# Attention and quantised MLP on eight cores: seed row, V projection, decode steps, scale load and product halves moved to other places in their engines' orders

## The chip, the cores and the metric

The kernel runs on the 8 cores of one Trainium2 chip. Each core takes one batch element of (256, 512) and runs the same program; nothing is exchanged between cores. The metric is the device time of one execution on the slowest core, in microseconds (us).

## The reference

```python
Q, K, V = (proj(Wq), proj(Wk), proj(Wv))          # x: (8, 256, 512), 16 heads of 16
att = jnp.einsum('bhqd,bhkd->bhqk', Q, K) * (1.0 / math.sqrt(Dh))
att = att + b[0]
m = mask[:, None, None, :]
att = att * m + (1.0 - m) * NEG_INF
att = jax.nn.softmax(att, axis=-1)
y = jnp.einsum('bhqk,bhkd->bhqd', att, V)
y = y.transpose(0, 2, 1, 3).reshape(B, T, C).transpose(0, 2, 1)   # (8, 256, 512)
...
Wg, Wu, Wd = (dequant_nvfp4(w, s) for ...)        # 4-bit codes times a scale per block of 32
gate = jnp.einsum('th,nh->tn', xt, Wg)            # h = 512, n = 4096
up = jnp.einsum('th,nh->tn', xt, Wu)
gelu = jnp.tanh(0.7978845608028654 * (gate + 0.044715 * gate ** 3)) * gate * 0.5 + gate * 0.5
out = jnp.einsum('tn,hn->th', gelu * up, Wd)
return x + out
```

## The kernel before, in words

Every engine runs a list of instructions written out by hand, in order; semaphores tie the lists together. Full precision is had from pairs of float16 parts, a high one made by ScalarE (`qk_high`, `w_high`, `x_high`, `max_high`, `inter_high`) and a low one by VectorE (`qk_low`, `w_low`, `x_low`, `max_low`, `inter_low`), so most products on TensorE come three times.

*The front.* TensorE runs 17 filler matmuls (WARM), projects Q and K of the first eight heads, runs 14 fillers (HOLD) and one more (KEEP), and projects V around them. Meanwhile the parts of Q and K are copied by DMA into `q_stack` and `k_stack`, in which every head also has rows for mask, bias and maximum. The rows of mask and bias ("seeds") go through DRAM: VectorE and ScalarE write them, GpSimd sends them out (L369) and back into `k_stack` (L376). GpSimd also sends K's low part (L255). The first tile waits for all of it.

*Attention.* The heads come in 8 duos (`DUOS`), two duos make a quad. For each duo TensorE makes 8 score tiles only for their maxima (`max_tile`, L745), VectorE reduces each to a column (`reduce_tile`, L605), TensorE transposes the eight columns (`transpose_maxima`, L757), and the result, split in two parts (L453, L609), goes by two small DMAs into `q_stack` (L460, semaphore `max_in`). The duo's scores (`score_half`, L769) then come with the maximum already subtracted, and ScalarE takes the exponentials (L470). `product_v` (L791) multiplies by V, in halves, at places that the tables `between` and `behind` give: key (duo parity, step), value (quad offset, step, half). A finished quad is copied by ScalarE (`copy_av`), transposed by TensorE (`transpose_y`, L813), normalised by VectorE (`normalise`, L616, L619) and split by GpSimd (`split_y`, L402, L404); ScalarE and VectorE split the last one (L520, L667). y_f has one buffer, so a normalise waits for the split before it. The tiles run 14 (TILES + AHEAD) ahead of the scores, in two PSUM banks.

*Weights.* The 16 pairs of 256 MLP rows are decoded by VectorE (`decode(n)`: L571, L573, L577), converted by ScalarE (`codes(n)`, L448; for pair 2 by VectorE, L585) and multiplied by their scales (L594 on VectorE, L395 on GpSimd for pairs 0 and 1: four multiplies, in the order half, half, split_y(0), half, split_y(1), half, split_y(2)). The scale halves come by SP (L288), each of the first four loads behind a `maxima_landed`.

*MLP.* For each pair TensorE runs `gate_or_up` twice (L882 to L884) and, one pair later, `down` (L896 to L898), which waits for `in_lo` (L681), made of `inter` (L675) and `in_hi` (L531). Pairs 0 and 1 run on the first 128 rows of y before the last quad is ready, and on the last 128 after it (`last_lo_s`).

## Time and profile before

| what | us |
|---|---|
| median of 3 runs | 209.09 |
| lowest, highest | 208.86, 209.28 |
| the profiled execution, its own time | 208.77 |
| its span, slowest core (5) | 206.9 |
| spans of the eight cores | 204.9 to 206.9 |
| TensorE, VectorE, ScalarE, GpSimd busy on core 5 | 197.6, 162.2, 111.5, 45.6 |

The span runs from a core's first instruction to its last. In the chain that ended last TensorE has 84% of the span, VectorE 11%, DMA 2%. A busy share is a mean over the front, attention and the MLP, which have different limits.

### The profile page before, as it was taken

What the parts mean: (1) busy time and instruction counts of PE and PEld (TensorE: products, weight loads), DVE (VectorE), ACT (ScalarE), POOL (GpSimd) and SP (SyncE); (2) the same over time, 40 slices, a digit from 0 to 9 for tenths busy, and PEclk for the clock granted to TensorE, in tenths of its full rate; (3) what the DMA queues carried; (4) which work ended last, traced back from release to release, by engine and by line L of the source; (5) the groups of instructions that cost most, each with busy time, mean ns of one, the idle gap of its engine ahead of it and who ended that gap; (6) DMA issues with size and microseconds to landing.
All of it is one profiled execution on the core that took longest, in us unless ns stands there. A gap on an engine that the chain in (4) does not pass through costs nothing.

```text
span 206.9 us, 4090 instructions; the slowest of 8 cores (204.9 to 206.9 us)
## 1 busy us (share of the span) xinstructions
PE 197.6 (95%) x1701; PEld 130.6 (63%) x1701; DVE 162.2 (78%) x213; ACT 111.5 (54%) x111; POOL 45.6 (22%) x31
## 2 busy tenths in 40 slices
PE   8999798979999999999999999999999999999994
PEld 2444242212323358987878878878878878878872
DVE  6699979876898799869889978878878878845222
ACT  3777668775696971585743752742742743611120
POOL 6430089138299962000000000000000000000000
PEclk9999999996999999999999999999999999999999
DMA  6737040330221387160854672483573572400002
GB/s 137 203 92 226 16 143 2 156 78 1 79 77 32 86 200 184 41 189 1 191 144 93 149 189 79 117 188 59 136 177 70 140 152 46 109 0 3 0 0 101
DMA packets 10566, 21.14 MB, mean 102 GB/s; under 512 B 1603, under 2 KB 5507, under 8 KB 10548
## 3 DMA queue, kind: packets, MB, share of 16 engines
q1 hardware_dynamic: 9792, 19.73, 38.4%
q0 software_dynamic: 432, 0.99, 1.4%
q8 instruction: 13, 0.21, 0.4%
q10 hardware_dynamic: 324, 0.17, 0.3%
q14 instruction: 5, 0.04, 0.1%
HBM read 17.96 MB, written 1.32 MB: 93 GB/s over the span
## 4 chain that ended last, share of the span: by engine, by line
PE 84%; DVE 11%; DMA 2%; ACT 1%; issue 1%; ACTq 0%
PE psum L882 14%; PE psum L883 13%; PE psum L884 13%; PE psum L791 7%; DVE maxima L605 7%; PE psum L897 7%; PE psum L898 7%; PE psum L896 7%; PE psum L745 6%; PE psum L819 3%; DMA q_stack<-max_rows 2%; PE psum L769 1%; PE psum L710 1%; PE psum L813 1%; DVE code L577 1%
## 5 line engine op out<-in xcount | busy, mean ns | idle before, releaser
L882 PE MATMUL psum<-y_hi,w_ring 128*128 128x256 f16 (+1 forms) x288 | 72.1, 261 | 0.3 <-issue 0.3
L884 PE MATMUL psum<-y_hi,w_ring 128*128 128x256 f16 (+1 forms) x288 | 72.0, 261 | 0.0
L883 PE MATMUL psum<-y_lo,w_ring 128*128 128x256 f16 (+1 forms) x288 | 72.0, 261 | 0.0
L594 DVE TENSOR_TENSOR w_ring<-code,scale_in 128x3072 f16<-128x3072 f16 x28 | 47.9, 1751 | 0.0
L605 DVE TENSOR_REDUCE maxima<-psum 128x1 f32<-128x512 f32 x64 | 41.1, 683 | 6.6 <-PE psum L745 6.4
L448 ACT CAST code<-code 128x3072 f16<-128x3072 fp8e4 x15 | 41.2, 2747 | 0.0
L470 ACT ACTIVATE p_exp<-psum,any_scale 128x1024 f32<-128x1024 f32 x32 | 35.2, 1118 | 10.3 <-PE psum L769 9.5
L531 ACT CAST in_hi<-inter 128x512 f16<-128x512 f32 x16 | 9.9, 618 | 43.0 <-DVE inter L675 43.0
L882 PEld LDWEIGHTS psum<-y_hi,w_ring 128*128 128x128 f16 x288 | 28.2, 98 | 3.8 <-issue 1.3
L883 PEld LDWEIGHTS psum<-y_lo,w_ring 128*128 128x128 f16 x288 | 28.2, 98 | 2.6
L884 PEld LDWEIGHTS psum<-y_hi,w_ring 128*128 128x128 f16 x288 | 28.2, 98 | 2.5
L896 PE MATMUL psum<-w_ring,in_hi 128*128 128x256 f16 (+1 forms) x96 | 29.6, 308 | 0.0
L897 PE MATMUL psum<-w_ring,in_hi 128*128 128x256 f16 (+1 forms) x96 | 29.6, 308 | 0.0
L898 PE MATMUL psum<-w_ring,in_lo 128*128 128x256 f16 (+1 forms) x96 | 29.6, 308 | 0.0
L745 PE MATMUL psum<-k_stack,q_stack 64*128 64x512 f16 x64 | 23.4, 392 | 3.8 <-DVE maxima L605 3.2
L395 POOL TENSOR_TENSOR w_ring<-code,scale_in 128x3072 f16<-128x3072 f16 x4 | 24.1, 6036 | 12.2 <-DMA scale_in<-scale_halves 12.1
L769 PE MATMUL psum<-q_stack,k_stack 64*128 64x512 f16 x64 | 22.3, 392 | 1.6 <-DMA q_stack<-max_rows 1.3
L675 DVE SCALAR_TENSOR_TENSOR inter<-psum,gelu 128x512 f32<-128x512 f32 x16 | 11.0, 690 | 15.9 <-PE psum L884 10.4
L791 PE MATMUL psum<-p_exp,v_rows 128*32 128x256 f32 x256 | 20.1, 401 | 0.0
L525 ACT ACTIVATE gelu<-psum 128x512 f32<-128x512 f32 x16 | 9.5, 596 | 19.4 <-PE psum L884 19.4
L681 DVE TENSOR_TENSOR in_lo<-inter,in_hi 128x512 f16<-128x512 f32 x16 | 11.1, 692 | 10.9 <-ACT in_hi L531 10.9
L745 PEld LDWEIGHTS psum<-k_stack,q_stack 64*128 64x128 f16 x64 | 5.7, 93 | 21.6 <-DVE maxima L605 15.2
(83 smaller groups left out, 179.7 us busy)
## 6 DMA issues: line engine op xcount, KB each, us to landing
scale_in<-scale_halves SPq DMA_DIRECT2D x32, 384.0 KB, 4.7
nibbles<-packed SPq DMA_DIRECT2D x16, 192.0 KB, 5.1
w_ring<-scales SPq DMA_DIRECT2D x1, 768.0 KB, 5.1
scale_halves<-w_ring POOLq DMA_DIRECT2D x1, 768.0 KB, 3.8
x_in<-x SPq DMA_DIRECT2D x2, 256.0 KB, 4.4
w_proj<-w_qkv SPq DMA_DIRECT2D x1, 384.0 KB, 6.3
k_stack<-qk_parts SPq DMA_DIRECT2D x3, 128.0 KB, 2.1
q_stack<-qk_parts SPq DMA_DIRECT2D x3, 128.0 KB, 2.1
```

Of the source, the lines that this page charges most:

```text
L448: nc.scalar.copy(code_16[:, n % 2], code_8[:, n % 2].bitcast(f8)).then_inc(code_s, 1)
L470: nc.scalar.activation(p_exp[:, k, :, i], psum[:, 2 * (k % 2):2 * (k % 2) + 2, :], ACT.Exp, scale=any_scale[:, :]).then_inc(exp_done, 1)
L594: nc.vector.tensor_tensor(w_ring[:, n % RING, a], code_16[:, n % 2], scale_in[:, n % 2, a].unsqueeze(1).broadcast_to([P, 2, COLS]), ALU.mu ...
L605: nc.vector.reduce_max(maxima[:, d % 2, column:column + 1], psum[:, 4 + n % 2, :], AX.X).then_inc(max_red, 1)
L745: nc.tensor.matmul(psum[:, 4 + n % 2, :], q_stack[rows, d, t * P:(t + 1) * P], k_stack[rows, d, :], start=True, stop=True).then_inc(max_mm, 1)
L791: last = nc.tensor.matmul(p_av[r:r + 32, queries], v_rows[:, k, head_of(g, e, i), :], p_exp[:, k, e, i, queries], start=(k == 0 and half = ...
L882: nc.tensor.matmul(dst, w_hi, y_hi[:, k, rows], start=(k == 0), stop=False)
L883: nc.tensor.matmul(dst, w_hi, y_lo[:, k, rows], start=False, stop=False)
L884: last = nc.tensor.matmul(dst, w_lo, y_hi[:, k, rows], start=False, stop=(k == TT - 1))
L896: nc.tensor.matmul(dst, v_hi, w_hi, start=(p == 0 and uu == 0), stop=False)
L897: nc.tensor.matmul(dst, v_hi, w_lo, start=False, stop=False)
L898: last = nc.tensor.matmul(dst, v_lo, w_hi, start=False, stop=(p == PAIRS - 1 and uu == 1))
```

## The change

It moves work; two small operations change engines or place, and fillers go. On SP, the weights of V for the first heads signal on their own (`rest_in`), those of the other heads on `unit_in`, and the first scale half waits for `maxima_landed(3)`. On GpSimd, the seed rows are sent before the identity matrix is built, and K's seeds before K's low part. On ScalarE, the seed row of the low part of the bias is gone; `w_high(0, 2, 3)` comes before Q and K's high parts; `codes(1)` behind `qk_high(3)`; `v_part(1)` and `copy_av` later. On VectorE, that seed row comes behind `bias_lo`, `decode(1)` behind tile 1, `decode(3)` behind `weights(2)`, `normalise` between two reductions. On TensorE, V comes right behind Q and K, then 9 fillers; the second V projection goes in four parts behind tiles 8 to 11; the product halves are spread otherwise; ten fillers in attention go; `transpose_y` comes a step, at the end a tile, earlier.

```diff
-HOLD = 14
+HOLD = 8
...
-            for u, first in ((0, 2), (1, 0)):
-                sp.dma_start(w_proj[:, u, first:3], w_qkv[:, u, first:3]).then_inc(rest_in, 16)
+            sp.dma_start(w_proj[:, 0, 2:3], w_qkv[:, 0, 2:3]).then_inc(rest_in, 16)
+            sp.dma_start(w_proj[:, 1], w_qkv[:, 1]).then_inc(unit_in, 16)
...
             sp.wait_ge(scale_out, 16)
+            maxima_landed(3)
             load_scales(0, (0,))
...
-            act.wait_ge(bias_lo_s, 1)
-            nc.scalar.activation(seed[:, 3, :], ones_row, ACT.Copy, scale=bias_lo[:, :]).then_inc(seed_set, 1)
+            act.wait_ge(rest_in, 16)
+            w_high(0, 2, 3)
...
-                    if k == AV_STEP and d % 2 == 0 and d > 0:
+                    if k == 0 and d % 2 == 1 and d > 1:
                         copy_av(d // 2 - 1)
+                    if (d, k) == (0, 2):
+                        v_part(1)
...
+            nc.vector.reduce_max(any_key[:, :], mask_row[:, :], AX.X).then_inc(any_set, 1)
...
+            dve.wait_ge(bias_lo_s, 1)
+            nc.vector.tensor_scalar(seed[:, 3, :], ones_row, bias_lo[:, :], None, ALU.mult).then_inc(seed_set, 1)
             w_low(0, 0, 0, 2)
...
+                    if k == Y_STEP + 1 and d % 2 == 1 and d > 1:
+                        normalise(d // 2 - 1)
+                    for n in tiles[1:2]:
+                        reduce_tile(n)
...
-            between = {(0, 0): (-1, 2, 0), (0, 1): (-1, 2, 1), (0, 2): (-1, 3, 0), (1, 2): (0, 0, 1), (1, 3): (0, 1, 0)}
-            behind = {(0, 2): (-1, 3, 1), (1, 1): (0, 0, 0), (1, 3): (0, 1, 1)}
+            between = {(0, 0): (-1, 1, 1), (0, 1): (-1, 2, 0), (0, 2): (-1, 3, 0), (0, 3): (-1, 3, 1),
+                       (1, 2): (0, 0, 1), (1, 3): (0, 1, 0)}
+            behind = {(0, 1): (-1, 2, 1), (1, 1): (0, 0, 0)}
...
+                if m in (2, 5, 6):
+                    nc.tensor.matmul(psum[0:1, 0, :], one, one.broadcast_to([P, T]), start=True, stop=True)
...
-                        nc.tensor.matmul(psum[0:1, 6, :], one, one.broadcast_to([P, T]), start=True, stop=True)
-                if m == (TILES + AHEAD) // 2 - 1:
-                    for t in range(TT):
-                        project_v(1, t)
+                        project_v(1, at)
...
-                    if d == 0 or (d % 2, k) not in between:
+                    if d == 0 and k > 0:
                         nc.tensor.matmul(psum[0:1, 2 * (k % 2), :], one, one.broadcast_to([P, T]), start=True, stop=True)
```

Three places in the engines' orders. First VectorE at the end of attention and the start of the MLP, before (L571, L573, L577 are decode, L585 a conversion, L616 and L619 normalise, L594 weights, L675 `inter`):

```order
L585 CAST code<-code 128x3072
L616 RECIPROCAL y_rec<-psum 128x16
L619 TENSOR_TENSOR y_f<-psum,y_rec 128x256
L571 TENSOR_SCALAR nibbles<-nibbles 128x384
L573 TENSOR_SCALAR code_size<-nibbles 128x768
L577 SCALAR_TENSOR_TENSOR code<-nibbles,code_size 128x768
L616 RECIPROCAL y_rec<-psum 128x16
L619 TENSOR_TENSOR y_f<-psum,y_rec 128x256
L667 TENSOR_TENSOR y_lo<-y_f,y_hi 128x4x2x32
L594 TENSOR_TENSOR w_ring<-code,scale_in 128x3072 x2
L675 SCALAR_TENSOR_TENSOR inter<-psum,gelu 128x512
```

and of the changed kernel:

```order
L587 CAST code<-code 128x3072
L618 RECIPROCAL y_rec<-psum 128x16
L621 TENSOR_TENSOR y_f<-psum,y_rec 128x256
L618 RECIPROCAL y_rec<-psum 128x16
L621 TENSOR_TENSOR y_f<-psum,y_rec 128x256
L674 TENSOR_TENSOR y_lo<-y_f,y_hi 128x4x2x32
L596 TENSOR_TENSOR w_ring<-code,scale_in 128x3072 x2
L573 TENSOR_SCALAR nibbles<-nibbles 128x384
L575 TENSOR_SCALAR code_size<-nibbles 128x768
L579 SCALAR_TENSOR_TENSOR code<-nibbles,code_size 128x768
L682 SCALAR_TENSOR_TENSOR inter<-psum,gelu 128x512
```

The three rows of decode(3) stood between the two normalises; now they stand between weights(2) and `inter`.

Second, VectorE around the first tile, before (L563 is `w_low`, L605 a tile's reduction, L609 `max_low`):

```order
L563 SCALAR_TENSOR_TENSOR w_ring<-w_proj,w_ring 128x256
L563 SCALAR_TENSOR_TENSOR w_ring<-w_proj,w_ring 128x3x256
L571 TENSOR_SCALAR nibbles<-nibbles 128x384
L573 TENSOR_SCALAR code_size<-nibbles 128x768
L577 SCALAR_TENSOR_TENSOR code<-nibbles,code_size 128x768
L605 TENSOR_REDUCE maxima<-psum 128x1 x9
L609 SCALAR_TENSOR_TENSOR max_rows<-psum,max_rows 8x128
```

and of the changed kernel:

```order
L565 SCALAR_TENSOR_TENSOR w_ring<-w_proj,w_ring 128x3x256
L607 TENSOR_REDUCE maxima<-psum 128x1 x2
L573 TENSOR_SCALAR nibbles<-nibbles 128x384
L575 TENSOR_SCALAR code_size<-nibbles 128x768
L579 SCALAR_TENSOR_TENSOR code<-nibbles,code_size 128x768
L607 TENSOR_REDUCE maxima<-psum 128x1 x7
L611 SCALAR_TENSOR_TENSOR max_rows<-psum,max_rows 8x128
```

The three rows of decode(1) stood before the first reduction; now two reductions are ahead of them. `w_low` of V's weights has gone up, ahead of Q and K's low parts.

Third, GpSimd in the front, before (`seed_rows` is the DRAM copy of the seeds):

```order
L353 MEMSET seed 1x256 x2
L358 DMA q_stack<-seed_rows 3x8x512 x2
L360 MEMSET ident 128x128
L362 ISA
L362 AFFINE_SELECT ident<-ident 128x128
L369 DMA seed_rows<-seed 16x1x160
L255 DMA k_stack<-qk_parts 32x2x512
L376 DMA k_stack<-seed_rows 5x8x512 x2
```

and of the changed kernel:

```order
L355 MEMSET seed 1x256 x2
L360 DMA q_stack<-seed_rows 3x8x512 x2
L366 DMA seed_rows<-seed 16x1x160
L367 MEMSET ident 128x128
L369 ISA
L369 AFFINE_SELECT ident<-ident 128x128
L376 DMA k_stack<-seed_rows 5x8x512 x2
L256 DMA k_stack<-qk_parts 32x2x512
```

The transfer of the seed rows is ahead of the identity matrix, and K's seeds are ahead of K's low part.

## Rows read from the trace of the kernel before

**Rows 1.** Cores: span and mean granted clock

```profile
core 2: 206.1 us, clock 0.999
...
core 5: 206.9 us, clock 0.992
...
core 7: 204.9 us, clock 0.999
```

**Rows 2.** Timeline, core 5: start us, us, engine, line, operation [idle before, releaser]

```profile
8.79 0.54 POOL L369 DMA_DIRECT2D seed_rows<-seed  x1 [1.26 <-ACT seed L486]
...
10.34 3.21 PE L827 MATMUL psum<-const-bfloat16-1.0 128*1 128x512 bf16 x14
...
11.02 1.20 POOL L376 DMA_DIRECT2D k_stack<-seed_rows  x2
...
14.13 0.35 DVE L571 TENSOR_SCALAR nibbles<-nibbles 128x384 uint32<-128x384 uint32 x1
...
15.29 0.34 SPq L309 DMA_DIRECT2D w_ring<-scales  x1
...
15.55 0.39 PE L745 MATMUL psum<-k_stack,q_stack 64*128 64x512 f16 x2 [0.26 <-DMA k_stack<-seed_rows]
...
15.99 2.48 DVE L605 TENSOR_REDUCE maxima<-psum 128x1 f32<-128x512 f32 x4
```

**Rows 3.** Timeline of SP's queue, core 1: start us, us

```profile
13.58 0.34 SPq L309 DMA_DIRECT2D w_ring<-scales  x1
```

**Rows 4.** Chain that ended last, core 5: start us, us, what

```profile
36.01 0.57 PE psum L791 x8
...
42.26 3.61 DMA q_stack<-max_rows
```

**Rows 5.** Timeline, core 5, attention: maxima transposes, scale loads, GpSimd's multiplies

```profile
29.28 0.27 PE L757 MATMUL psum<-ident,maxima 128*8 128x128 f32 x1
...
40.72 18.86 SPq L288 DMA_DIRECT2D scale_in<-scale_halves  x3
...
40.72 0.27 PE L757 MATMUL psum<-ident,maxima 128*8 128x128 f32 x1
...
44.87 5.99 POOL L395 TENSOR_TENSOR w_ring<-code,scale_in 128x3072 f16<-128x3072 f16 x1 [7.38 <-DMA scale_in<-scale_halves]
...
55.57 6.01 POOL L395 TENSOR_TENSOR w_ring<-code,scale_in 128x3072 f16<-128x3072 f16 x1 [4.72 <-DMA scale_in<-scale_halves]
...
55.95 0.27 PE L757 MATMUL psum<-ident,maxima 128*8 128x128 f32 x1
...
59.06 5.97 SPq L288 DMA_DIRECT2D scale_in<-scale_halves  x2
...
62.80 6.02 POOL L395 TENSOR_TENSOR w_ring<-code,scale_in 128x3072 f16<-128x3072 f16 x1
```

**Rows 6.** Timeline, core 5, into the MLP: VectorE, then TensorE

```profile
79.41 0.42 DVE L619 TENSOR_TENSOR y_f<-psum,y_rec 128x256 f32<-128x256 f32 x1
...
82.31 0.42 DVE L619 TENSOR_TENSOR y_f<-psum,y_rec 128x256 f32<-128x256 f32 x1
...
89.09 0.38 PE L896 MATMUL psum<-w_ring,in_hi 128*128 128x512 f16 x1
```

**Rows 7.** Timeline, core 7: GpSimd, VectorE, TensorE

```profile
54.31 6.01 POOL L395 TENSOR_TENSOR w_ring<-code,scale_in 128x3072 f16<-128x3072 f16 x1 [3.07 <-DMA scale_in<-scale_halves]
...
69.64 7.47 DVE L585 CAST code<-code 128x3072 f16<-128x3072 fp8e4 x1
...
87.00 0.38 PE L896 MATMUL psum<-w_ring,in_hi 128*128 128x512 f16 x1
```

**Rows 8.** Core 1: stretches (us; busy and count by engine; granted clock), then the timeline

```profile
23.00:24.00 1.00, 0.09 (x1) 0.09 (x1) 1.00 (x3) 0.40 (x1) 0.00 (x0) 1.00 0.01 2
...
27.00:28.00 1.00, 1.00 (x12) 1.00 (x11) 0.03 (x1) 0.00 (x0) 1.00 (x1) 0.50 0.68 237
...
30.90 0.27 PE L757 MATMUL psum<-ident,maxima 128*8 128x128 f32 x1
```

More of the change, by code:

```diff
@@ L133, in build @@
         rest_in = sem("rest_in")
+        unit_in = sem("unit_in")
         mask_row_in = sem("mask_row_in")
@@ L269, in step_tiles @@
             return [n for n in range(first, first + 2) if n < TILES * DUOS]
-        Y_STEP, AV_STEP, MAX_STEP = 3, 3, 1
+        Y_STEP, MAX_STEP = 2, 1
         first_slots, last_slots, all_slots = slice(0, 1), slice(1, 2), slice(0, 2)
@@ L359, in _ @@
                     [SEEDS_Q, SLOTS, T])).then_inc(seed_q_in, 16)
-            nc.gpsimd.memset(ident[:, :], 0.0).then_inc(ident_in, 1)
-            pool.wait_ge(ident_in, 1)
-            nc.gpsimd.affine_select(out=ident[:, :], in_=ident[:, :], compare_op=ALU.not_equal, fill=1.0, base=0,
-                                    pattern=[[-1, P]], channel_multiplier=1).then_inc(ident_in, 1)
             wait_apart(pool, pool_spare, seed_fixed, 3)
@@ L369, in _ @@
             pool.dma_start(seed_dram[0:5], seed[:, 0:5, :].rearrange("b r t -> b (r t)")).then_inc(seed_k_out, 16)
-            pool.wait_ge(qk_lo_s, qk_count(0, 1))
+            nc.gpsimd.memset(ident[:, :], 0.0).then_inc(ident_in, 1)
+            pool.wait_ge(ident_in, 1)
+            nc.gpsimd.affine_select(out=ident[:, :], in_=ident[:, :], compare_op=ALU.not_equal, fill=1.0, base=0,
+                                    pattern=[[-1, P]], channel_multiplier=1).then_inc(ident_in, 1)
             wait_apart(pool, pool_spare, k_fixed, 1)
-            fill(pool, 1, 1, 0, first_slots, k_low_in)
             pool.wait_ge(seed_k_out, 16)
@@ L377, in _ @@
                     [SEEDS_K, SLOTS, T])).then_inc(seed_k_in, 16)
+            pool.wait_ge(qk_lo_s, qk_count(0, 1))
+            fill(pool, 1, 1, 0, first_slots, k_low_in)
             wait_apart(pool, pool_spare, scale_big, 2)
@@ L492, in _ @@
             fill(act, 0, 0, 0, first_slots, first_in)
-            act.wait_ge(rest_in, 32)
-            w_high(0, 2, 3)
+            act.wait_ge(unit_in, 16)
             w_high(1, 0, 3)
-            codes(0)
             act.wait_ge(v_fixed, 2)
             v_part(0)
+            codes(0)
+            qk_high(3)
             codes(1)
-            qk_high(3)
             qk_high(4)
@@ L634, in _ @@
             x_low(1)
-            nc.vector.reduce_max(any_key[:, :], mask_row[:, :], AX.X).then_inc(any_set, 1)
+            w_low(1, 0, 2, 3)
             qk_low(0)
@@ L641, in _ @@
             decode(0)
-            w_low(1, 0, 2, 3)
             w_low(2, 1, 0, 3)
-            decode(1)
             for n in range(TILES + AHEAD):
                 reduce_tile(n)
+                if n == 1:
+                    decode(1)
                 if n == TILES:
@@ L653, in _ @@
                 for k in range(TT):
-                    for n in step_tiles(d, k):
+                    tiles = step_tiles(d, k)
+                    for n in tiles[0:1]:
+                        reduce_tile(n)
+                    if k == Y_STEP + 1 and d % 2 == 1 and d > 1:
+                        normalise(d // 2 - 1)
+                    for n in tiles[1:2]:
                         reduce_tile(n)
@@ L657, in _ @@
                         max_low(d + 1)
-                    if k == Y_STEP and d % 2 == 1 and d > 1:
-                        normalise(d // 2 - 1)
                 if d == DUOS - 2:
@@ L662, in _ @@
                     vector_codes(2)
-            decode(3)
             normalise(QUADS - 1)
@@ L684, in _ @@
             weights(2)
+            decode(3)
             for p in range(PAIRS):
@@ L825, in _ @@
             nc.tensor.matmul(psum[:, 6, 0:1], ones_row[:, 0:P], any_key[:, :], start=True, stop=True).then_inc(any_mm, 1)
-            for n in range(HOLD):
-                nc.tensor.matmul(psum[0:1, 4, :], one, one.broadcast_to([P, T]), start=True, stop=True)
             pe.wait_ge(proj_lo_s, 2)
@@ L830, in _ @@
                 project_v(0, t)
-            for n in range(KEEP):
+            for n in range(HOLD + KEEP):
                 last = nc.tensor.matmul(psum[0:1, 4, :], one, one.broadcast_to([P, T]), start=True, stop=True)
@@ L848, in _ @@
                     elif n < 3 * TT:
-                        nc.tensor.matmul(psum[0:1, 6, :], one, one.broadcast_to([P, T]), start=True, stop=True)
-                if m == (TILES + AHEAD) // 2 - 1:
-                    for t in range(TT):
-                        project_v(1, t)
+                        project_v(1, at)
+                    elif n == 3 * TT:
+                        nc.tensor.matmul(psum[0:1, 0, :], one, one.broadcast_to([P, T]), start=True, stop=True)
             for d in range(DUOS - 1):
@@ L922, in _ @@
             gate_or_up(0, 1, first_rows, (0,))
+            transpose_y(g)
             gate_or_up(0, 1, first_rows, (1,))
-            gate_or_up(1, 0, first_rows, (0,))
-            transpose_y(g)
-            gate_or_up(1, 0, first_rows, (1,))
+            gate_or_up(1, 0, first_rows)
             gate_or_up(1, 1, first_rows)
```

1 line of the change is left out of this document (removed).

## The prediction

> **What bounds the kernel now.** I read the cores first [rows 1]: 204.9 us on core 7, 206.9 on core 5, the slowest. Then I asked where that spread comes from, and marked one point in each core: the start of the first down matmul (L896), called D. On core 5 it is 89.09 and the span ends 117.8 later; on core 7 it is 87.00 and the end is 117.9 later [rows 1, 6, 7]. What follows D is the same everywhere, a TensorE without gaps; the time is decided by when D comes.
>
> Backwards from D, three chains follow each other.
>
> *The tail chain, VectorE.* The third normalise ends in y_f (L619) at 79.41 on core 5; decode(3) follows, the last normalise's y_f is at 82.31, and D is 9.68 after the first of these [rows 6]. Ahead of them VectorE stands in decode(2): on core 7 its last step, the cast L585, begins at 69.64 and takes 7.47 [rows 7], until GpSimd's fourth multiply is over. So VectorE's tail hangs on GpSimd.
>
> *The GpSimd chain.* Four multiplies (L395) of 6.0 us with two splits of y between them: 44.87, 55.57, 62.80 and one more [rows 5]. From the second multiply to D: 33.52 on core 5, 32.69 on core 7 [rows 5 to 7]. The first multiply ends at 50.86, the second starts at 55.57: it waits for a scale half that SP sends only when duo 4's maxima have landed. That 4.7 us gap is the only slack in this chain.
>
> *The attention chain up to duo 3's maxima.* The transposes of maxima (L757) mark the duos: 29.28 for duo 1, 40.72 for duo 3 [rows 5]. TensorE's first tile is at 15.55 [rows 2]. Duo 3's maxima take 3.61 us from VectorE's last piece to landing [rows 4], because the first scale load leaves at 40.72 too, at the instant of the transpose [rows 5]. Undisturbed, a transpose's maxima have landed 3.11 later (55.95 to 59.06, the next held load [rows 5]); here it took 5.2.
>
> **The change, part by part.**
>
> *Held load and GpSimd.* The first half now leaves when duo 3's maxima have landed: transpose(3) + 3.11. It took 4.15 from issue to multiply (40.72 to 44.87 [rows 5]); so the first multiply starts at transpose(3) + 7.26 and, 6.07 long, ends at + 13.3. The second half's load follows duo 4's landing, about 5.3 + 3.1 + 4.2 = 12.6 after transpose(3): no longer late. Before, on core 5, the second multiply came 14.85 after transpose(3) (55.57 - 40.72); now 13.3, a gain of 1.5. The wait for the slow landing disappears as well, but it feeds attention behind duo 3, which no longer decides: see below.
>
> *Attention rebalanced* (product halves moved, y transposed a step earlier, av_sb copied a step later, ten fillers less). A product half costs TensorE 0.57 [rows 4]. VectorE needs 8 x 0.6 + 0.3 = 5.1 per duo (four reductions in 2.48 [rows 2]). Between the transposes of duos 1 and 3, 11.44 apart, one half (0.57) goes out of a stretch in which TensorE is the slower: -0.55. What is won behind transpose(3) meets the GpSimd chain: TensorE would reach the first gate tile about 25.8 after transpose(3), yet it needs GpSimd's second split at about 13.3 + 6.0 + 1.2 + 6.0 + 1.2 = 27.7. I price it at nothing; its cover is this wait of some 2 us. Were GpSimd faster, it would be worth 1 to 2 us.
>
> *The front.* The seed row moves from ScalarE (GpSimd's transfer waited on it to 8.79 [rows 2]) to VectorE, so that transfer can leave sooner, by the 1.26 that GpSimd idled and by the identity matrix, now behind it: 1.5 to 2 us. The seeds of K, issued from 11.02 to 12.22, then leave before K's low part, by my estimate at 10 to 11, and land 1 to 2 us sooner; K's low part leaves up to 0.6 later, still ahead of the old 12.2. TensorE has V behind Q and K, and 9 fillers for 15: 6 x 0.22 (14 in 3.21 from 10.34 on [rows 2]) less, so it is ready at 13.9 instead of about 15.2. The third condition is Q and K, whose landing SP shows: 15.29 on core 5 [rows 2], 13.58 on core 1 [rows 3]; nobody issues these earlier. So the first tile lies between 13.9 (all landed) and 15.55 (Q as late as on core 5). I take 14.7, since the transfers it competes with are spread out. Gain 0.85, bounds 0 and 1.65.
>
> decode(1) costs VectorE 1.86 (14.13 to the first reduction at 15.99 [rows 2]) and goes behind tile 1. Before, VectorE took 13.29 from 15.99 to transpose(1) at 29.28 for 16 reductions, two Q/K low parts and one maxima part: 9.6 + 1.2 + 0.3 = 11.1, so 2.2 idle. Now 12.95 of work; V's second half in pieces, not in one block, removes about half of the idleness, but TensorE itself stands 1.4 us at tile 4 and VectorE twice some 0.3: 13.9, that is +0.6 (bounds -0.3 and +1.9).
>
> *The tail.* decode(3), from between the normalises to behind weights(2) and still ahead of inter(0). The last y_f no longer waits 2.90 for it (79.41 to 82.31) but for GpSimd's third split, 1.22 alone (62.80 - 55.57 - 6.01), and the first y_f's own end, some 0.5: about 1.70, so -1.20. Behind weights(2) nothing covers the 1.86: +1.86. Net +0.66, in full, as VectorE decides D. Transposing y a tile earlier, and av_sb, cost nothing: TensorE would have D by its own work 0.6 sooner. If VectorE should not decide, D is bounded by that, -0.6. SP's load_packed(5) waits for decode(3) and holds load_scales(4); both are used some 10 us later.
>
> *decode(2).* On core 7 its first three steps were through before the fourth multiply; D came 32.69 after the second one, against 33.52. With attention ahead of GpSimd all cores start decode(2) early: -0.83 on core 5. The Trainium skill, "SBUF — State Buffer" (Summary: rules for kernel authors), says that a VectorE operation in a two-port mode, or with two SBUF inputs, fully blocks beside a GpSimd one until the first has finished. By that rule each step not yet begun when a multiply starts waits its 6 us; the row of L585 (7.47) agrees, and packed codes that land late would put core 5's 0.83 back.
>
> **Sum for core 5.** First tile 14.7; + 0.44 to the first reduction; + 13.9: transpose(1) at 29.05; + 11.44 - 0.55: transpose(3) at 39.95; + 13.3: second multiply at 53.3 (was 55.57); + 32.69 + 0.66: D at 86.65 (was 89.09); + 117.8: 204.45, 2.4 less. The cores without a clock fall ended between 204.9 and 206.1 [rows 1], so the slowest of eight may stand 0.5 above this sum: span 205.0. The profiled execution's time is 208.77 for a span of 206.9, 1.87 outside; the median of the runs is 209.09, 0.3 higher. 205.0 + 1.87 + 0.3 = **207.2 us**, 0.9% faster.
>
> **The rivals.**
> 1. *One clock fall remains (207.7 to 208.7).* On core 1 the granted clock was 0.50, 1.2 GHz, at 27 us, after TensorE had been busy 0.09 us in the one from 23 to 24; transpose(1) came at 30.90, core 5's at 29.28 [rows 5, 8]: about 1.5 us. For: TensorE's stand at tile 4 while decode(1) runs, and fewer fillers. Against: V in pieces. One core is enough to set the time, but need not be the slowest: 207.2 - 0.5 + 1.5 = 208.2.
> 2. *The front gives nothing (208.0 to 208.6).* Q's transfers land at 15.3 to 15.6 as on core 5, and decode(1) is then dear. 207.2 + 0.85 = 208.1. For: nothing issues them earlier. Against: core 1's 13.58.
> 3. *The tail isn't bound by VectorE (206.1 to 206.6).* Then +0.66 is not paid, and the earlier split pays 0.6.
> 4. *Slower: the clock falls twice on one core ahead of transpose(3)*, at tile 4 and again in duos 0 and 1 where the fillers are gone: 2 x 1.5 on 207.2 is 210.2. It decides against the change from 2.3 us of such loss on, since everything there moves D one to one: GpSimd no longer has the 4.7 us gap that swallowed part of it (core 1: transpose(1) 1.6 later than core 5's, span no longer).
> 5. *The change does nothing*: the second multiply still comes 14 or more behind transpose(3), because the held load itself starts the chain later. 208.8 to 209.4.
>
> **How the numbers follow.** Forecast (206.6 to 207.7) 0.40; rival 1 0.19; rival 2 0.14; rival 3 0.08; rival 4 0.08; rival 5 0.11. This kernel's measurement tells 0.2%, 0.4 us, from no change. Faster: the first four, less 0.01 at their upper end, 0.80; same: rival 5 and a mild rival 4, 0.12; slower 0.08. The range runs from 206.1 (the front's 13.9, or rival 3) to 208.9 (rivals 1 and 2 together).
>
> **What the changed profile would show.** First tile near 14.7, GpSimd's seed transfer near 7; transpose(3) near 40.0 and its maxima landed 3.1 later, the first scale load leaving just then; the second multiply right behind the first, 13.3 after transpose(3); TensorE idle about 2 us before the first gate tile; D 33.35 after the second multiply, with decode(3) between weights(2) and inter(0), and TensorE waiting for in_lo at D. The forecast is wrong if the first tile stays at 15.5, if the granted clock falls to 0.5 before transpose(3), or if GpSimd still waits for the second half.

## The result, and the profile after

The changed kernel takes 209.9 us (median of 4 runs), the kernel before 209.06 (median of 6): the ratio is 1.0049, 95% interval 1.0029 to 1.0068. It is slower, by 1.0 us; forecast were 207.2. Two further runs of the changed kernel, at 227 and 229 us (with them the median is 210.29), and a few of later kernels fell into a disturbance in which the granted clock of a whole die is lower; they are left out everywhere else.

The profiled execution took 209.84 us for a span of 208.0. Its cores, from the view of spans and clocks (to be held against [rows 1]):

```profile
core 0: 206.1 us, clock 1.000
core 1: 206.2 us, clock 1.000
core 2: 205.5 us, clock 1.000
core 3: 206.4 us, clock 1.000
core 4: 205.8 us, clock 1.000
core 5: 205.5 us, clock 1.000
core 6: 206.7 us, clock 0.992
core 7: 208.0 us, clock 0.984
```

Two things are to be seen: six cores without a clock fall lie at 205.5 to 206.4, no earlier than their like before, and the time is that of one core that had a long one. Every execution records spans and clocks of its eight cores, so this can be counted. I call a core record with a mean granted clock under 0.9955 one with a fall. The kernel before, over 110 undisturbed executions: 34% of the records without a fall, mean 205.2 us; 63% at about 0.992, mean 206.7; only 3% lower. The changed kernel, over 4: 50% without, mean 206.0; 22% at about 0.992, mean 206.7; 28% at about 0.984, mean 207.9. The slowest of eight is 207.4 on average before and 208.25 after, and the time is 1.8 above it in both. So a core without a fall is 0.8 slower than before; the falls are rarer but longer, and what they add to the slowest of eight is the same 2.2 before and after (207.4 against 205.2, 208.25 against 206.0).

Here and below, "first tile" is the start of TensorE's first score tile, transpose(n) that of the transpose of duo n's maxima, and D, as in the prediction, that of the first down matmul.

The front on core 5, from the timeline, the answer to [rows 2] (columns: start, duration, engine, line, operation, tiles, idle before and what ended it):

```profile
6.78 0.54 POOL L366 DMA_DIRECT2D seed_rows<-seed  x1 [0.17 <-issue]
11.01 1.32 POOL L376 DMA_DIRECT2D k_stack<-seed_rows  x2 [2.82 <-DMA seed_rows<-seed]
11.52 2.12 PE L839 MATMUL psum<-const-bfloat16-1.0 128*1 128x512 bf16 x9
12.31 0.57 POOL L256 DMA_DIRECT2D k_stack<-qk_parts  x1
13.14 0.34 SPq L310 DMA_DIRECT2D w_ring<-scales  x1
15.05 0.39 PE L753 MATMUL psum<-k_stack,q_stack 64*128 64x512 f16 x2 [1.41 <-DMA k_stack<-qk_parts]
15.46 1.29 DVE L607 TENSOR_REDUCE maxima<-psum 128x1 f32<-128x512 f32 x2 [1.96 <-PE psum L753]
```

The seed rows leave 2.0 us earlier than in [rows 2], and K's seeds are issued at 11.01 as before (11.02): the transfer now takes 4.2 us from issue to landing. K's low part queues behind them, at 12.31 where it was 10.44, is the last to land, and TensorE stands 1.41 us idle ahead of the first tile. On core 7 that idle has a sequel, in the view of busy time by stretch:

```profile
core 7: us, PE busy (x) PEld busy (x) DVE busy (x) ACT busy (x) POOL busy (x), PEclk, DMA share, GB/s
14.00:15.00 1.00, 0.44 (x2) 0.00 (x0) 0.37 (x1) 1.00 (x1) 0.00 (x0) 1.00 0.21 69
15.00:16.00 1.00, 0.00 (x0) 0.00 (x0) 0.00 (x0) 1.00 (x1) 0.00 (x0) 1.00 0.03 12
...
17.00:18.00 1.00, 0.99 (x5) 0.21 (x3) 1.00 (x3) 0.00 (x0) 0.00 (x0) 0.67 0.43 61
18.00:20.00 2.00, 1.90 (x7) 0.74 (x6) 1.93 (x4) 0.06 (x1) 0.00 (x0) 0.50 0.96 329
...
22.00:24.00 2.00, 2.00 (x10) 0.91 (x10) 0.71 (x2) 1.18 (x1) 0.00 (x0) 0.50 0.04 6
24.00:25.00 1.00, 1.00 (x7) 0.55 (x6) 1.00 (x2) 0.13 (x1) 0.00 (x0) 0.91 0.00 0
```

TensorE does nothing from 15 to 16, and from 17.7 to 24.1 the granted clock is 0.50, 1.2 GHz. Six projection matmuls (L726) take 1.46 us at 18.44, where the six before the fall took 0.83, and transpose(0) comes at 25.65, 9.5 behind the first tile; on core 5 it comes 8.0 behind it (23.05).

The rest of core 5, again the timeline, the answer to [rows 5] and [rows 6]:

```profile
29.52 0.27 PE L765 MATMUL psum<-ident,maxima 128*8 128x128 f32 x1
...
40.70 0.27 PE L765 MATMUL psum<-ident,maxima 128*8 128x128 f32 x1
...
43.88 13.04 SPq L289 DMA_DIRECT2D scale_in<-scale_halves  x3
...
48.07 12.16 POOL L397 TENSOR_TENSOR w_ring<-code,scale_in 128x3072 f16<-128x3072 f16 x2 [9.24 <-DMA scale_in<-scale_halves]
...
69.56 7.46 DVE L587 CAST code<-code 128x3072 f16<-128x3072 fp8e4 x1
...
87.51 0.39 PE L904 MATMUL psum<-w_ring,in_hi 128*128 128x512 f16 x1 [0.38 <-DVE in_lo L688]
```

The held load leaves 3.2 behind transpose(3), GpSimd multiplies twice without a gap, and TensorE waits for in_lo at D, as forecast. D is 87.51, the end 118.0 later.

### The profile page after: what moved, and what is told of

Its sections match the earlier page's. It is cut to its first block, busy times and chain, and to the rows that moved or that the text cites. A ratio compares the mean times of both kernels' runs of the same rounds, so it can differ in the third digit from the quotient of the medians.

```text
span 208.0 us, 4059 instructions; the slowest of 8 cores (205.5 to 208.0 us)
## 1 busy us (share of the span) xinstructions
PE 195.0 (94%) x1685; PEld 129.9 (62%) x1685; DVE 163.1 (78%) x214; ACT 110.1 (53%) x110; POOL 46.2 (22%) x31
## 4 chain that ended last, share of the span: by engine, by line
PE 65%; DVE 18%; DMA 8%; issue 4%; POOL 1%; ACT 1%; POOLq 0%; SPq 0%; DVEq 0%
PE psum L892 12%; PE psum L890 12%; PE psum L891 12%; DVE maxima L607 9%; PE psum L904 7%; PE psum L906 7%; PE psum L905 7%; PE psum L753 5%; DMA seed_rows<-seed 4%; PE psum L799 3%; DVE code L587 3%; DMA nibbles<-packed 2%; DVE w_ring L596 2%; DMA k_stack<-qk_parts 2%; DVE code L579 1%
## 5 line engine op out<-in xcount | busy, mean ns | idle before, releaser
L753 PE MATMUL psum<-k_stack,q_stack 64*128 64x512 f16 x64 | 24.4, 406 | 6.0 <-DVE maxima L607 3.7
L397 POOL TENSOR_TENSOR w_ring<-code,scale_in 128x3072 f16<-128x3072 f16 x4 | 24.7, 6187 | 9.4 <-DMA scale_in<-scale_halves 9.3
L682 DVE SCALAR_TENSOR_TENSOR inter<-psum,gelu 128x512 f32<-128x512 f32 x16 | 11.0, 689 | 15.8 <-PE psum L892 10.3
L799 PE MATMUL psum<-p_exp,v_rows 128*32 128x256 f32 x256 | 19.4, 389 | 0.3 <-ACT p_exp L472 0.2
```

Of the source, the lines that this page charges most:

```text
L753: nc.tensor.matmul(psum[:, 4 + n % 2, :], q_stack[rows, d, t * P:(t + 1) * P], k_stack[rows, d, :], start=True, stop=True).then_inc(max_mm, 1)
L799: last = nc.tensor.matmul(p_av[r:r + 32, queries], v_rows[:, k, head_of(g, e, i), :], p_exp[:, k, e, i, queries], start=(k == 0 and half = ...
```

## The experiments

All were timed beside the kernel before, e8, e9, e14 and e16 over 4 or 5 executions each (32 to 40 core records), the others over 9 to 12. "Records with a fall" and "without" are counted as above. The parts of the change are: *front* (seed row, queue order, early V, 9 fillers), *decode(1)* behind tile 1, *pieces* (V's second half among tiles 8 to 11), *held load*, *attention*, and *decode(3)*.

| run | parts of the change in it | ratio to before (95%) | span of cores without a fall | records with a fall |
|---|---|---|---|---|
| changed | all | 1.0049 (1.0029, 1.0068) | 206.0 | 50% |
| e1 | all, K's low part first | 1.0063 (1.0034, 1.0092) | 206.5 | 67% |
| e2 | all, 15 fillers | 1.0072 (1.0043, 1.0100) | 206.6 | 58% |
| e3 | all but decode(3) | 1.0081 (1.0050, 1.0112) | 205.9 | 72% |
| e4 | all, decode(3) later still | 1.0046 (1.0017, 1.0074) | 206.1 | 79% |
| e5 | held load | 1.0017 (1.0003, 1.0030) | 205.3 | 44% |
| e6 | held load, attention | 1.0007 (0.9992, 1.0022) | 204.9 | 48% |
| e7 | all but decode(1) | 1.0058 (1.0032, 1.0085) | 205.1 | 47% |
| e8 | front, decode(1), pieces | 1.0165 (1.0143, 1.0188) | 207.0 | 84% |
| e9 | pieces, held load, attention | 0.9890 (0.9870, 0.9910) | 204.3 | 0% |
| e10 | all but the front | 1.0011 (0.9996, 1.0026) | 205.9 | 46% |
| e11 | e9 + seed row and queue order | 0.9908 (0.9878, 0.9939) | 204.6 | 5% |
| e12 | e9 + early V, 9 fillers | 0.9930 (0.9900, 0.9961) | 203.8 | 18% |
| e13 | e7 with 15 fillers | 0.9939 (0.9917, 0.9961) | 205.0 | 5% |
| e14 | e9 + decode(3) | 0.9914 (0.9892, 0.9936) | 204.9 | 0% |
| e15 | e9 + decode(1) | 0.9989 (0.9970, 1.0008) | 205.3 | 47% |
| e16 | e12 with 13 fillers | 0.9879 (0.9857, 0.9902) | 204.1 | 0% |

**First set: one thing undone or moved in the changed kernel.**

e1:
```diff
 wait_apart(pool, pool_spare, k_fixed, 1)
+pool.wait_ge(qk_lo_s, qk_count(0, 1))
+fill(pool, 1, 1, 0, first_slots, k_low_in)
 pool.wait_ge(seed_k_out, 16)
...
-pool.wait_ge(qk_lo_s, qk_count(0, 1))
-fill(pool, 1, 1, 0, first_slots, k_low_in)
```


> The changed kernel with one thing undone: GpSimd issues K's low part ahead of K's seeds again, as the kernel before does; the seed rows' own transfer stays ahead of the identity matrix. Theory A (the front): K's low part lands last and TensorE stands idle ahead of the first tile, and the granted clock falls behind that idle. Then here K's low part leaves near 10.4 us instead of 12.0 to 12.8, the seeds near 11.1 to 12.3, the first tile comes at 14.0 to 14.7 on most cores (changed kernel: 15.05 to 16.15), fewer cores show 0.50 near 18 us, and the time is 0.99 to 0.998 of the kernel before, 1 to 2 us below the changed one. Rival B (the tail alone costs): the first tile comes earlier, but the ratio stays above 1.0. Rival D (the seeds are then the last to land): the first tile stays at 15.0 or later, ratio 1.002 to 1.007.

On core 5 GpSimd issues K's low part at 10.75 and the seeds to 12.60; the first tile comes at 15.62, having waited 1.73 us for the seeds. Rival D held, in the first tile and in the ratio (1.0063, inside its range): of these two transfers the one issued last lands last, and their order is no cure.

e2:
```diff
-HOLD = 8
+HOLD = 14
```


> The changed kernel with 15 fillers instead of 9 behind V in the front. Theory C (too few fillers leave TensorE idle ahead of the first tile and that lets the granted clock fall): the first tile stays within 0.2 us of the changed kernel's, since it waits for K's low part and not for TensorE, no core shows a granted clock of 0.50 between 17 and 24 us, and the time is 0.5 to 1.5 us below the changed kernel's, ratio to the kernel before 0.997 to 1.001. Rival (the falls have nothing to do with that idle): clocks as in the changed kernel, ratio 1.003 to 1.007.

Not what theory C said: the share with a fall doesn't shrink, though those at 0.9875 or below go from 28 to 14%. Nor does the first tile stay: it comes at 15.95 on the mean of eight cores, 15.39 in the changed kernel, and on four of them TensorE is still in its own work and fillers up to it. Something else lets the clock fall; the later runs name it.

e3:
```diff
+decode(3)
 normalise(QUADS - 1)
...
 weights(2)
-decode(3)
```


> The changed kernel with decode(3) put back ahead of the last normalise. The prediction priced its move at +0.66. If so, the first down matmul comes 32.7 behind GpSimd's second multiply (33.37 in the changed kernel), and the time is 0.5 to 0.7 us below the changed kernel's: ratio 1.000 to 1.003. If VectorE doesn't decide that point, TensorE comes there no earlier and the ratio stays at 1.004 to 1.006. Theory A says that even then it isn't faster than the kernel before, as the front is unchanged.

e4:
```diff
 weights(2)
-decode(3)
 for p in range(PAIRS):
     if p > 0:
         inter_low(p - 1)
+    if p == 1:
+        decode(3)
```


> The changed kernel with decode(3) behind the low part of pair 0's intermediate, so that the first down matmul doesn't wait for it. TensorE waited 0.38 for VectorE at that matmul in the changed kernel, so no more than 0.4 us is to be had if TensorE's own work comes next: 33.0 behind the second multiply, ratio 1.002 to 1.004. If decode(3) delays GELU of pair 1 and with it TensorE one pair later, the 0.4 is given back behind the first down matmul and the stretch from there to the end grows from 118.0 to 118.4 or more: ratio 1.004 to 1.007.

In both, D comes 32.80 to 32.83 behind the second multiply on every core, instead of 33.34 to 33.38: 0.54 less, and the stretch from D to the end doesn't grow (core 1 of e4: 87.96 to 205.8, 117.8). The two agree because TensorE's own work comes next at 32.8. Both expectations missed the ratio or the size: e3's 1.0081 lies above its range, and e4 gained more than 0.4 at D. The ratios don't show the 0.54, since the falls scatter by more: the front drew worse here, with a first tile at 16.28 (e3) and 16.12 (e4) on the mean of eight cores against 15.39 in the changed kernel's profile.

**Second set: parts apart.** e5 adds one line to the kernel before:
```diff
 sp.wait_ge(scale_out, 16)
+maxima_landed(3)
 load_scales(0, (0,))
```


> The kernel before with one edit: the first scale load waits for duo 3's maxima. Theory E (the sum was made on the one core whose landing was slow): on the cores of the kernel before without that disturbance the second multiply came 13.6 to 14.3 behind transpose(3), here it comes 13.3 to 13.9 behind it, a gain of about 0.3 us, ratio 0.998 to 1.001. The prediction's own step says 1.5 us: ratio 0.993 to 0.996. Rival (the held load starts GpSimd's chain later than it helps): the first multiply comes 7.4 or more behind transpose(3), the second 14 or more, ratio 1.001 to 1.003.

The second multiply comes 13.2 to 13.8 behind transpose(3), and the ratio is a hair above 1. Cores without a fall gain nothing (205.3, 205.2 before); those with one lie at 207.3 where they were 206.7. The gap in GpSimd's chain had been swallowing part of a fall: before, the second multiply came only 12.5 and 13.0 behind a late transpose(3) on cores 1 and 3, here 13.2 to 13.8 on all. It is gone. Core 2 shows the fall which this kernel and the one before share:

```profile
23.00:24.00 1.00, 0.08 (x1) 0.00 (x0) 1.00 (x3) 0.21 (x1) 0.00 (x0) 1.00 0.06 18
...
26.00:27.00 1.00, 1.00 (x14) 0.80 (x14) 1.00 (x2) 0.65 (x1) 0.27 (x1) 0.88 0.70 242
27.00:28.00 1.00, 1.00 (x12) 1.00 (x11) 0.03 (x1) 0.00 (x0) 1.00 (x1) 0.50 0.49 166
```

e6 takes the attention's tables, Y_STEP, av_sb's copy, the fillers of the duos and the tail's transpose_y from the change as well:
```diff
-        Y_STEP, AV_STEP, MAX_STEP = 3, 3, 1
+        Y_STEP, MAX_STEP = 2, 1
...
-                    if d == 0 or (d % 2, k) not in between:
+                    if d == 0 and k > 0:
```


> The kernel before with the held load and the rebalanced attention (product halves, y and av_sb copies, normalise, fillers of the duos, order of the first gate and up tiles), but with its own front, tile stage and tail. If GpSimd's chain bounds, the attention adds only its shorter stretch ahead of transpose(3), 0.3 to 0.5 us: ratio 0.996 to 0.999. If fewer fillers in the duos cause the granted clock to fall, more cores than in the kernel before (4% of them at a mean clock of 0.9875 or below) show it here, and the ratio is above 1.001. Theory A/E together expect no such increase, as the falls of the changed kernel lie ahead of transpose(0).

Cores without a fall gain 0.3, and the fillers taken out of the duos bring no more falls: 48% with one, 44% in e5, 66% before. The ratio, 1.0007, is above the 0.996 to 0.999 expected, as the cores with a fall lie at 207.4 without the gap, 206.7 with it.

e7:
```diff
+decode(1)
 for n in range(TILES + AHEAD):
     reduce_tile(n)
-    if n == 1:
-        decode(1)
```


> The changed kernel with decode(1) back ahead of the first tile. Theory F (decode(1) behind tile 1 makes TensorE stand 1.3 us at tile 3, costs time in the tile stage and lets the granted clock fall there): from the first tile to transpose(0) 6.2 to 6.5 us instead of 8.0, at transpose(1) 0 to 0.6 us gained if VectorE is not late at the first tile, few cores below 0.9875, and the time 1 to 1.5 us below the changed kernel's: ratio 0.996 to 1.000. Rival (the falls come from the idle ahead of the first tile): the share of cores below 0.9875 stays near 30% and the ratio stays at 1.003 or above.

Half of each: transpose(0) is 6.6 behind the first tile instead of 8.0 and cores without a fall gain 0.9, but the falls remain. Core 5, where GpSimd issued K's low part at 12.61 and the first tile came at 16.13:

```profile
15.00:16.00 1.00, 0.00 (x0) 0.00 (x0) 0.96 (x2) 1.00 (x1) 0.00 (x0) 1.00 0.03 9
16.00:17.00 1.00, 0.87 (x7) 0.63 (x8) 0.66 (x2) 0.44 (x1) 0.00 (x0) 1.00 0.85 98
17.00:18.00 1.00, 0.78 (x5) 0.19 (x2) 1.00 (x3) 0.00 (x0) 0.00 (x0) 0.86 0.63 221
18.00:19.00 1.00, 1.00 (x4) 0.44 (x4) 0.90 (x2) 0.00 (x0) 0.00 (x0) 0.50 0.93 319
```

e8 is the converse of e6, the first stage alone:
```diff
-HOLD = 14
+HOLD = 8
...
+                if n == 1:
+                    decode(1)
...
-                    for t in range(TT):
-                        project_v(1, t)
+                        project_v(1, at)
```


> The kernel before with the change's front and tile stage alone (seed row by VectorE, V behind Q and K, GpSimd's order, 9 fillers, decode(1) behind tile 1, V's second half in pieces); attention, scale load and tail as before. Theories A and F: here is the loss: transpose(1) comes 0 to 0.5 us later than in the kernel before on cores without a clock fall, about 30% of the cores show a mean clock of 0.9875 or below, ratio 1.003 to 1.007. Rival (the loss is in the tail and the held load): ratio 0.997 to 1.001.

More than theories A and F said: 1.0165. Without the held load and the new attention transpose(4) is 6.7 to 7.3 behind transpose(3), 5.55 in the changed kernel, and the second multiply 13.7 to 14.7; transpose(3) itself is 11.84 behind transpose(1), 11.44 in the kernel before. Why the new tile stage costs more beside the old attention was not taken apart.

**Third set: build up from what is left.** e9 is the kernel before with pieces, held load and attention; beside e6 the tile stage and v_part(1) differ:
```diff
 max_tile(2 * m)
+if m in (2, 5, 6):
+    nc.tensor.matmul(psum[0:1, 0, :], one, one.broadcast_to([P, T]), start=True, stop=True)
...
 elif n < 3 * TT:
-    nc.tensor.matmul(psum[0:1, 6, :], one, one.broadcast_to([P, T]), start=True, stop=True)
-if m == (TILES + AHEAD) // 2 - 1:
-    for t in range(TT):
-        project_v(1, t)
+    project_v(1, at)
+elif n == 3 * TT:
+    nc.tensor.matmul(psum[0:1, 0, :], one, one.broadcast_to([P, T]), start=True, stop=True)
```


> The kernel before with V's second half in pieces among the first tiles, the held load and the rebalanced attention; the front, decode(1) ahead of the first tile and the tail as before. Theory G (the new front and decode(1) behind tile 1 are the loss, the rest a gain): first tile at 15.7 as in the kernel before, transpose(1) 13.1 behind it on cores without a clock fall, transpose(3) + 11.17, second multiply + 13.45, first down matmul + 32.82: 86.3, span 204.3 on such cores, and at most a fifth of the cores with a clock fall; slowest of eight 205.5 to 206.5, ratio 0.990 to 0.995. Rival (the falls come from what V's pieces and the fillers there do): as many falls as in the kernel before or more, ratio 0.998 to 1.004.

206.77 us, 1.1% faster than the kernel before, and no record with a fall. Core 3, from the timeline:

```profile
15.05 0.38 PE L838 MATMUL psum<-const-bfloat16-1.0 128*1 128x512 bf16 x1
15.36 0.39 PE L750 MATMUL psum<-k_stack,q_stack 64*128 64x512 f16 x2
...
22.33 0.27 PE L762 MATMUL psum<-ident,maxima 128*8 128x128 f32 x1
...
24.46 0.39 PE L750 MATMUL psum<-k_stack,q_stack 64*128 64x512 f16 x1 [0.57 <-DVE maxima L607]
...
28.80 0.27 PE L762 MATMUL psum<-ident,maxima 128*8 128x128 f32 x1
```

The fillers reach right up to the first tile, and transpose(1) is 6.5 behind transpose(0), where it was 7.6 without a fall in the kernel before and e5, and 8.9 to 9.1 with one. Against e6 (1.0007) this edit is worth 1.2%: it takes away the idle stretch from 23 to 24 and with it the old kernel's own falls. It is the part of the change that pays; the pieces and the four fillers beside them were not tried apart.

e10 is the changed kernel with the front undone:
```diff
-HOLD = 8
+HOLD = 14
...
-            act.wait_ge(rest_in, 16)
-            w_high(0, 2, 3)
+            act.wait_ge(bias_lo_s, 1)
+            nc.scalar.activation(seed[:, 3, :], ones_row, ACT.Copy, scale=bias_lo[:, :]).then_inc(seed_set, 1)
```


> The changed kernel with its front undone (seed row by ScalarE, V behind 14 fillers, GpSimd's and SP's order as before); decode(1) stays behind tile 1. Splits the two suspects. If the front causes the falls: at most a fifth of the cores at 0.9875 or below, the first tile at 15.7, transpose(1) 14.5 behind it, span of clean cores 206.2, ratio 0.997 to 1.001. If decode(1) behind tile 1 causes them: ratio 1.004 to 1.008, falls as in the changed kernel, transpose(0) 8.3 to 9.9 behind the first tile on a third of the cores.

e11 and e12 are e9 with one half of the front each:
```diff
+pool.wait_ge(seed_set, 1)
...
+pool.dma_start(seed_dram[0:5], seed[:, 0:5, :].rearrange("b r t -> b (r t)")).then_inc(seed_k_out, 16)
 nc.gpsimd.memset(ident[:, :], 0.0).then_inc(ident_in, 1)
```


> The same kernel as the first of this set, with one part of the new front: the seed row by VectorE, its transfer ahead of the identity matrix, K's seeds ahead of K's low part. The prediction's step says that the landings move forward; TensorE is ready only at 15.4 here, so at most 0.3 us are won: ratio to the first of this set 0.998 to 1.000. If the last of GpSimd's transfers simply becomes K's low part, landing as late as the seeds did or later, the first tile comes 0 to 0.5 us later and the ratio is 1.000 to 1.003 of it.

```diff
-for n in range(HOLD):
-    nc.tensor.matmul(psum[0:1, 4, :], one, one.broadcast_to([P, T]), start=True, stop=True)
 pe.wait_ge(proj_lo_s, 2)
 for t in range(TT):
     project_v(0, t)
-for n in range(KEEP):
+for n in range(HOLD + KEEP):
```


> The same kernel as the first of this set, with the other part of the new front: V right behind Q and K, 9 fillers behind it, the loads of the projection weights and ScalarE's order that belong to it. If TensorE's idle ahead of the first tile (fillers over at 13.9, the last landing at 15 to 16) lets the granted clock fall: a third of the cores or more with a fall behind the first tile, ratio to the first of this set 1.003 to 1.008. If the idle is harmless: the first tile 0 to 0.5 us earlier and the ratio 0.997 to 1.000 of it.

Neither half does the harm of both. With the seed row alone TensorE's own work and fillers last to 15.0 or longer and cover most of the late landing (idle 0 to 0.85 us on the eight cores, 5% falls); with early V alone the landing is the old one, but the fillers end at 13.8 to 14.7 (idle 0.7 to 1.7 us, 18%; none of the eight cores profiled has a fall, so the share comes from the clocks of the other executions). Both ratios, 1.0018 and 1.0040 of e9, are in the ranges that went with a loss, though e12's share of falls is below the third expected. Together, in e7, the idle is 1.6 to 3.5 us and 47% have a fall. e10, without any of it, keeps 46%, with TensorE idle for 0.45 us at most ahead of the first tile: a second cause.

**Fourth set: the two causes by themselves.** e13 is e7, and e16 is e12, with more fillers:
```diff
-HOLD = 8
+HOLD = 14
```
(+12 in e16.)

> The changed kernel with decode(1) ahead of the first tile and 15 fillers instead of 9: against the run with decode(1) moved alone (47% of the cores with a mean clock below 0.9955) only the idle ahead of the first tile is filled. If that idle causes the falls: 10% of the cores or less below 0.9955, slowest of eight 1.5 us or more below that run's 208.7, ratio 0.992 to 0.998. If not: 40% or more, ratio 1.004 to 1.008.

> The kernel with V right behind Q and K and the old seed row and queue order, with 13 fillers instead of 9. If the idle ahead of the first tile caused its falls (18% of the cores): 5% or less here, with clean cores at 203.8 to 204.1, ratio 0.986 to 0.989. If early V as such causes them: as many falls, ratio 0.991 to 0.995.

47% become 5%, and 18% become none. e13 is 1.2% below e7 by fillers alone, which compute nothing: cores without a fall take the same (205.0, 205.1), and the slowest of eight comes down from 208.7 to 205.95. The idle ahead of the first tile is the first cause. e14 and e15 are e9 with decode(3), or decode(1), where the change has it.

> The fastest kernel so far (V's pieces, held load, attention; old front and tail) with decode(3) behind VectorE's third pair of weights, as in the change. No clock fall hides it here: first down matmul 33.36 behind the second multiply instead of 32.82, time 0.5 to 0.6 us longer: ratio 0.9915 to 0.992. If nothing hangs on it: ratio 0.989.

> The fastest kernel so far with decode(1) behind tile 1, nothing else. Theory F: transpose(1) 14.5 behind the first tile instead of 13.1 to 13.45 on clean cores, first tile no earlier than TensorE's 15.0 to 15.5, clock falls on 40% of the cores or more, ratio 0.996 to 1.001. If the falls of the run with only the front undone came from elsewhere: none here, ratio 0.993 to 0.996.

e14: D is 33.36 to 33.38 behind the second multiply on seven of eight cores, and cores without a fall take 0.6 more: where no fall hides it, decode(3)'s move costs what its term says. e15: 1.0% more than e9, from one move of 1.9 us of VectorE's work. Core 3, stretches and timeline:

```profile
18.00:19.00 1.00, 0.98 (x7) 0.51 (x6) 0.93 (x3) 0.00 (x0) 0.00 (x0) 1.00 0.73 209
19.00:20.00 1.00, 0.00 (x0) 0.00 (x0) 1.00 (x2) 0.34 (x1) 0.00 (x0) 1.00 1.00 399
20.00:21.00 1.00, 0.71 (x2) 0.18 (x2) 0.90 (x3) 1.00 (x1) 0.00 (x0) 0.58 1.00 359
21.00:22.00 1.00, 1.00 (x3) 0.23 (x3) 0.64 (x2) 1.00 (x1) 0.00 (x0) 0.50 0.56 171
```

```profile
18.67 0.96 DVE L579 SCALAR_TENSOR_TENSOR code<-nibbles,code_size 128x768 uint32<-128x768 uint32 x1
...
20.29 0.60 PE L751 MATMUL psum<-k_stack,q_stack 64*128 64x512 f16 x1 [1.31 <-DVE maxima L607]
```

VectorE is in decode(1), both PSUM banks of the tiles wait for their reduction, TensorE stands 1.31 us, and the clock is 0.50 from shortly behind 20 to 26. transpose(0) comes 9.7 behind the first tile on this core, 8.0 on the five that kept their clock; in e9 it is 6.6 to 7.0 on all. This is the second cause. It costs twice: cores without a fall take 1.0 us more than in e9 (205.3, 204.3), and the falls add 1.1 to the slowest of eight.

The account closes. e10 is e9 with both moves of decode: 0.9890 + 0.0099 (e15) + 0.0024 (e14) is 1.0013, and 1.0011 was measured; the new front brings it to 1.0049. From e9 to the changed kernel it is 1.6%: 1.0 for decode(1), 0.2 for decode(3), 0.4 for the front.

The fastest is e16: 206.55 us, ratio 0.9879 (0.9857 to 0.9902). Its interval and that of e9 overlap.

## Why the prediction was wrong, step by step

**The failed step is the price of clock falls:** "the slowest of eight may stand 0.5 above this sum". It stands 2.2 above a core without a fall (208.25 against 206.0), and did so in the kernel before. The text knew one of the places, "TensorE's stand at tile 4 while decode(1) runs", and the missing fillers, but gave one fall 0.19 and two 0.08 for a whole execution of eight cores; in truth every second core record has one. Its own sign of being wrong, the granted clock at 0.5 before transpose(3), is what the profile shows. Rival 4 had the size, two falls' worth on one core, but not the place: core 7 has one stretch of 6.4 us behind an idle ahead of the first tile, which the text didn't name, and none in duos 0 and 1. That its 210.2 is within 0.3 of the 209.9 measured is in part luck.

**The sum was too low as well, by 1.5** (204.45 against 206.0). The price of falls makes up 1.7 of the 3.2 us between the 205.0 forecast for the slowest core and 208.25, the terms below the rest; and since the falls add as much before as after, it is by these terms that the changed kernel is slower and not only less fast than forecast. The pieces took the old kernel's falls away, and the front and decode(1) put new ones in their place.

**The first tile, forecast 14.7, came at 15.4** in the profile, mean of eight cores, and at 15.9 over the three traces with this front (changed, e3, e4), against 15.7 over the three with the old one (before, e5, e6). The mis-sized terms are "K's low part leaves up to 0.6 later", which was 1.9 (10.44 to 12.31), and the seeds leaving at "10 to 11". The order of SP's transfers, on which the forecast made the first tile hang, did come forward: SP was through its wait at 13.14 instead of 15.29. It was not the one that comes last.

**The gain was counted on the wrong core.** Core 5 was the slowest because of its own disturbance: its second multiply came 14.85 behind transpose(3) and D 33.52 behind that [rows 5, 6]. It was also a core with a clock fall (0.992 in [rows 1]), which the comparison left out: TensorE stood 1.34 us for duo 3's late maxima, and the granted clock fell behind that. From the view by stretch, core 5 of the kernel before:

```profile
44.00:45.00 1.00, 0.41 (x3) 0.09 (x1) 1.00 (x3) 1.00 (x2) 0.14 (x1) 1.00 0.09 9
45.00:46.00 1.00, 0.09 (x1) 0.09 (x1) 0.35 (x1) 0.49 (x1) 1.00 (x1) 1.00 0.00 1
...
48.00:49.00 1.00, 1.00 (x10) 0.31 (x10) 0.59 (x2) 0.68 (x3) 1.00 (x1) 0.50 0.00 0
```

So a core with a fall was compared with a sum that has none. Core 4 of the same trace, without a fall:

```profile
41.09 0.27 PE L757 MATMUL psum<-ident,maxima 128*8 128x128 f32 x1
...
45.35 5.99 POOL L395 TENSOR_TENSOR w_ring<-code,scale_in 128x3072 f16<-128x3072 f16 x1 [7.50 <-DMA scale_in<-scale_halves]
...
54.96 6.01 POOL L395 TENSOR_TENSOR w_ring<-code,scale_in 128x3072 f16<-128x3072 f16 x1 [3.62 <-DMA scale_in<-scale_halves]
```

There it is 13.87, and 32.69 to D. So the gains of 1.5 (held load) and 0.83 (decode(2)) were to be had on core 5 (and the second on core 1, with 33.33); on cores without a fall the held load had 0.6 to give by the forecast, and gave 0.3, to 13.6. By means over cores without a fall, before and after:

| stretch | before | forecast | after |
|---|---|---|---|
| first tile | 15.8 | 14.7 | 15.3 |
| to transpose(1) | 13.9 | 14.35 | 14.5 |
| to transpose(3) | 11.4 | 10.9 | 11.2 |
| to the second multiply | 13.9 | 13.3 | 13.6 |
| to D | 32.7 | 33.35 | 33.4 |
| D | 87.7 | 86.65 | 88.0 |

(Cores 0, 2, 4, 6, 7 of before, 0 to 5 of after.) From the first tile to D such a core needs 72.6 us instead of 72.0, which is most of the 0.8 by which it is slower over all executions; in this pair of traces the first tile, 0.5 earlier, gives most of it back. The stretch to transpose(3) was mis-sized too: "-0.55" for the product half that goes out was -0.26 (11.18 against 11.44). The forecast's D was only 1.1 below such a core, not the 2.4 that the comparison with core 5 showed.

**Right, by the same rows:** +0.6 to transpose(1), though as a net: by e15 against e9 decode(1)'s move alone costs 1.0 there, and V in pieces gives back 0.4; the load leaving 3.1 behind transpose(3) (3.2), the second multiply right behind the first; VectorE deciding D, 33.35 forecast and 33.36 measured; decode(3)'s +0.66, which was 0.54 to 0.6. That attention behind transpose(3) is worth nothing, as GpSimd's chain goes first, agrees with e5 and e6, in which D comes 38.8 to 38.9 behind the first multiply with the old attention and the new.

**decode(2)** ran early on all cores, as forecast, and then its cast took 7.46 us from 69.56 beside GpSimd's fourth multiply (68.68 to 75.41), ending 1.6 behind it, and D on core 5 came 33.36 behind the second multiply, without the 0.83. The Trainium skill, "SBUF — State Buffer" (Summary: rules for kernel authors), has the later of two such operations of VectorE and GpSimd block until the first is through; this row agrees.

**What stays open:** why a seed transfer that is issued 2 us earlier lands no earlier (the DMA engines' share is 0.90 or more in the stretches from 6 to 8 on core 5, and transfers already under way are a rival that no run tests), why GpSimd's last transfer takes 5 us on a core now and then, and why the idle lets the clock fall on one core and not on another (core 5 of the changed kernel idled 1.41 us and kept 1.00, core 7 idled 1.71 and lost it).

## What to carry to other kernels

Before a gain is counted on the slowest core, compare its stretches with the other cores' of the same trace: what only it has is luck, and another core will draw it next time. Treat each new idle stretch of TensorE between busy ones as a price on a share of the cores, here 0.7 us for one to about 0.992 in the changed kernel and up to 3.4 for a longer one in e7, its late first tile included, and with eight cores assume that one pays; count that price over many executions and not from one profile. An edit that takes slack out of a later chain makes the disturbances ahead of it dearer (e5: 0.1 us on cores without a fall, 0.6 on those with one), so it pays only once they are gone. When a bundle of moves comes out slower, build up from the kernel before as well as undoing one at a time: with two causes at work, undoing one of them (e2, e7) showed no gain in the time.
